# The attention loop of a three-block kernel, written out step by step

### Which function is being tuned?

```python
x = x + 0.5 * ffn_block(layernorm(x))   # attention with a 64-wide latent, then one of 4 experts per token
x = x + attention(layernorm(x))         # causal attention, 16 heads of 8, with a shared rotary part of 32
x = x + 0.5 * ffn_block(layernorm(x))
```

```python
scores = jnp.einsum('bhqd,bhkd->bhqk', q, k) / np.sqrt(HEAD_DIM)
scores = jnp.where(causal, scores, -jnp.inf)
attn = jax.nn.softmax(scores, axis=-1)
out = jnp.einsum('bhqk,bhkd->bhqd', attn, v)...
x = x + out @ Wo.T
top = jnp.argmax(rmsnorm(x) @ gate_w.T + gate_b, axis=-1)   # one expert per token
x = x + expert[top](rmsnorm(x))
```

### What does the change do?

`attention_steps` now calls `step(t, t % 2)` for every `t` from the first to the last with a Python number. The hardware loop and its two-step body are gone; the order of the work within a step and from step to step is as before. Wherever the code asks `isinstance(t, int)` or `isinstance(b, int)`, it now always has a number, and the values of the waits are constants.

```diff
             start = s["first"] + s["first_at"] // SLOTS + s["ahead"]
-            full = s["first"] + s["last_at"] // SLOTS, s["first"] + B + s["first_at"] // SLOTS
-            full = full[0] + (full[1] - full[0]) % 2, full[1]
+            stop = s["first"] + B + s["last_at"] // SLOTS
             begin(eng, s)
-            for t in range(start, full[0]):
-                step(t, t % 2)
-            with eng.Fori(0, (full[1] - full[0]) // 2) as i:
-                for n in range(2):
-                    step(2 * i + (full[0] + n), (full[0] + n) % 2)
-            stop = s["first"] + B + s["last_at"] // SLOTS
-            for t in range(full[1], stop):
+            for t in range(start, stop):
                 if after is None or t < stop - AHEAD:
                     step(t, t % 2)
                     continue
```

### Where does the old version spend its time?

One profiled execution on the slowest core, in us unless ns is written; L12 is line 12 of the kernel. 1 busy time (PEld: TensorE's weight loads), 2 busy tenths in 40 slices (PEclk: granted clock), 3 DMA queues, 4 the chain that ended last, 5 costly groups with the idle time before them and its releaser, 6 DMA issues. The chain is left out here.

```text
span 2903.1 us, 65588 instructions
## 1 busy us (share of the span) xinstructions
PE 2405.7 (83%) x18143; PEld 1312.9 (45%) x18207; DVE 1816.1 (63%) x7878; ACT 1676.1 (58%) x2766; POOL 1762.0 (61%) x2114
## 2 busy tenths in 40 slices
PE   1689887888985957999999999958998898899498
PEld 0244444344444843444444545523444344444287
DVE  3678776777852226666666666547786787787122
ACT  1267776676762433655555555535776676677344
POOL 6578877797643454444434443366887797784344
PEclk9999999999997977999999999968999999999699
DMA  2233423342414847565555555223333343332276
GB/s 71 68 90 80 101 64 83 81 93 72 94 36 155 246 123 149 106 128 113 125 115 118 118 112 119 55 51 88 79 85 89 74 92 74 78 84 59 90 235 187
DMA packets 229141, 296.12 MB, mean 102 GB/s; under 512 B 25220, under 2 KB 193611, under 8 KB 219632
## 3 DMA queue, kind: packets, MB, share of 16 engines
q1 hardware_dynamic: 217024, 264.45, 39.2%
q0 software_dynamic: 11392, 27.36, 2.8%
q10 hardware_dynamic: 432, 0.92, 0.1%
HBM read 211.03 MB, written 83.97 MB: 102 GB/s over the span
## 5 line engine op out<-in xcount | busy, mean ns | idle before, releaser
L1427 DVE CUSTOM_DVE_ANT_0 masked<-ps_max,con 128x512 bf16<-128x512 f32 (+3 forms) x3072 | 1396.5, 487 | 588.3 <-PE ps_max L1159 494.2
L829 ACT ACTIVATE probs<-ps_scores 128x1024 f32<-128x1024 f32 x960 | 973.3, 1020 | 526.0 <-PE ps_scores L1141 260.2
L1159 PE MATMUL ps_max<-kstack,qstack 112*128 112x512 bf16 (+3 forms) x3072 | 792.5, 314 | 149.0 <-DVE mx L1427 129.8
L626 POOL TENSOR_SCALAR_AFFINE_SELECT probs<-probs 128x512 f32<-128x512 f32 x768 | 479.0, 639 | 559.0 <-ACT probs L829 557.5
L1141 PE MATMUL ps_scores<-qstack,kstack 113*128 113x512 bf16 (+3 forms) x3072 | 677.4, 303 | 39.8 <-ACT probs L829 21.7
L1159 PEld LDWEIGHTS ps_max<-kstack,qstack 112*128 112x128 bf16 x3072 | 265.4, 101 | 643.1 <-DVE mx L1427 496.8
L1181 PE MATMUL ps_pv<-probs,vones 128*18 128x512 f32 (+3 forms) x6144 | 544.7, 447 | 5.8 <-POOL probs L626 4.8
L1141 PEld LDWEIGHTS ps_scores<-qstack,kstack 113*128 113x128 bf16 x3072 | 280.3, 98 | 188.1 <-ACT probs L829 50.9
L1427 DVE DVE_READ_ACCUMULATOR2_ANT mx<- 128x1 f32 x3072 | 253.4, 83 | 0.1
L1144 PE MATMUL ps_scores<-qrope,krope 128*128 128x384 bf16 (+3 forms) x960 | 247.7, 295 | 0.0
L1181 PEld LDWEIGHTS ps_pv<-probs,vones 128*18 128x18 f32 x6144 | 124.8, 97 | 240.9 <-issue 207.5
(11 more groups left out here) (158 smaller groups left out, 3026.1 us busy)
## 6 DMA issues: line engine op xcount, KB each, us to landing
probs<-wexp_dram SPq DMA_DIRECT2D x70, 578.0 KB
kstack<-k_dram SPq DMA_DIRECT2D x576, 64.0 KB
q_dram<-qparts SPq DMA_DIRECT2D x48, 384.0 KB, 2.5
k_dram<-kparts SPq DMA_DIRECT2D x48, 384.0 KB, 2.6
qstack<-q_dram SPq DMA_DIRECT2D x96, 192.0 KB
tok<-sorted_dram SPq DMA_DIRECT2D x70, 257.0 KB, 3.2
qstack<-r_dram SPq DMA_DIRECT2D x64, 256.0 KB
kstack<-r_dram SPq DMA_DIRECT2D x64, 256.0 KB
```

The lines of the kernel that those rows point to most:

```text
L626: last = pool.affine_select(out=v, in_=v, compare_op=ALU.is_ge, fill=0.0, base=0, pattern=[[0, 4], [1, P]], channel_multiplier=-1)
L829: act.activation(probs[quad % 2][:, piece, :], ps_scores[c % 2][:, :], ACT.Exp, scale=s["scale"])\
L1159: last = pe.matmul(ps[:, k * width:(k + 1) * width], qstack[par][0:s["krows"], h + k, i * P:(i + 1) * P], kstack[par][0:s["krows"], h + k, ...
L1427: last = dve.tensor_tensor_reduce(masked[n % 2][:, k * width:(k + 1) * width], ps_max[n % 2][:, k * width:(k + 1) * width], const("mask")[ ...
```

### How fast was the old version?

| | before |
|---|---|
| time, median of 3 runs | 2895.42 us (2893.24 to 2906.18) |
| the profiled execution, its own time | 2905.18 us |
| its span | 2903.1 us |
| mean granted TensorE clock | 0.939 of full speed |
| instructions | 65588 |
| PE busy | 2405.7 us (83%) |
| DVE busy | 1816.1 us (63%) |
| ACT busy | 1676.1 us (58%) |
| POOL busy | 1762.0 us (61%) |
| instruction queues q8 and q14 | 293 packets, 3.39 MB |
| share of "issue" in the chain that ended last | 4% |

### Faster or slower?

Change in run time: -3.1%.

The written-out kernel takes 2808.7 us (median of 4 runs, 2804.5 to 2813.18) against 2895.88 us (median of 4) beside it. The ratio is 0.9693, with a 95% interval of 0.9664 to 0.9721, so it is about 3% faster. The two profiled executions show the same kernels with spans of 2903.1 and 2805.6 us, 97.5 us apart; that execution of the kernel before was one of its longer ones.

What follows compares the result with a forecast made beforehand. PE was taken to set the pace where the change acts. 8 jumps (80 to 96 us) and 5 jumps (15 us) give 95 to 111 us, in the middle 103: 2895 - 103 = 2792 us, range 2762 to 2825 us.

Steps and rivals of the forecast that it cites:

- PE (or another engine) gets its next instructions late: At the loops' jumps back: all engines nearly or fully idle at 358 and 458 us, read as instructions arriving late.
- 8 jumps at 10 to 12 us give 80 to 96 us: First and third stage: 8 jumps back, rounds of 100 us against 88 us for two steps, save 80 to 96 us.
- 5 jumps of the second stage at 3 us give 15 us: Second stage: PE loses about 1.8 us, then about 1.1 us more at clock 0.72; 5 jumps save 15 us.
- all 13 holes lie on the path: All three stages: every engine stands still in the holes, so the whole 95 to 111 us comes off the time.
- the register arithmetic costs nothing apart from the jumps: Looped steps: the register arithmetic for the waits goes away with the jumps and by itself saves nothing.
- straight code might be fetched too slowly, 2952 us; the written-out steps at 44 us speak against it: Rival: 32 written-out steps each wait 5 us for code, adding 57 us, 2952 us; chance of slower 0.04.

### Why was the prediction right, and what was off?

The prediction was 2792 us, with a range of 2762 to 2825 us; measured were 2808.7 us, 87 us less than before and not 103. The direction and the main mechanism held: the loops' jumps back leave an engine without instructions. The engine was named wrongly for 8 of the 13 jumps, the price of a jump was mis-sized, and some of its arguments rested on rows that don't say what was read in them.

**The main cause: VectorE (DVE) stops at every jump back of its loop, and in the first and third stage the whole kernel waits for it.** With the steps written out on DVE alone and loops left on all other engines, the kernel took 2832.5 us against 2902.5 us beside it, 70 us of the gain. With all engines but DVE written out it took 2900.4 us: no gain. Most of the rest is in the second attention stage, 19 us, where DVE and TensorE (PE) both stop.

**Step: "PE (or another engine) gets its next instructions late".** Right as to the jump, off as to the engine for 8 of the 13 jumps. It was read from stretches in which all engines were idle, and such a stretch can't say which engine began. The waits do: at 465 us DVE had waited 8.85 us for nothing in the profile, while PE had waited 8.53 us for DVE. The trace has DVE's jump back at 456.12 us. Its next instructions came late because the kernel's own transfers were in flight: from 458 to 463 us the DMA queues carried stack loads (the transfers that fill `qstack` and `kstack`) alone, the first instruction packet came at 463.01 us, and DVE went on at 464.96 us. With those loads cut to one row each, the DVE stops in these two stages fell from 5.7 to 8.9 us to 2.8 to 3.1 us; with the loops' bodies beginning 8 slots later, where DMA is quiet, to 2.2 to 2.4 us. The same number of jumps at the old place kept 6.4 to 7.2 us. The Trainium skill, "Runtime: NRT & Kernel Launch", section "Instruction fetch mechanics", says of this: "Branching breaks sequential prefetch", and that a jump to code outside the two blocks held has to wait for a transfer. For DVE the traces agree, with stops of 1.9 to 8.9 us at the jumps back, and 2.0 us of idle time without a cause in the profile in the whole written-out kernel. For PE they show more than two blocks held: from 400 to 600 us its written-out steps take 12 packets of 16.4 KB in 4.5 steps, so a body of two steps takes five or more, and in the loop PE jumps back at 452.7 and 552.8 us with none fetched.

**Why DVE and not another engine.** In the first stage DVE's is the only loop body that is fetched anew: from 400 to 600 us no packet came on PE's queue q8, and with DVE written out the other queue, q14, carried 7 packets, no more than DVE's own straight code needs. The other four streams jump back as often, with their code still there, and wait for DVE.

**Step: 8 jumps at 10 to 12 us give 80 to 96 us.** Mis-sized, though only just: 78.5 us is below the 80 to 96. The first stage is 40.1 us shorter, the third 38.4 us: 78.5 us, or 9.8 a jump. The 12 us are 100 us a round less 88 us for two steps, both read from stretches 4 or 12 us wide. By the starts of DVE's instructions two steps last 88.8 us, and by its jumps back the rounds last 96.9 to 100.1 us, 98.4 on average, 9.6 more. The price has two parts: the stop itself, 7.3 and 7.0 us on average in the two stages, and 2.6 to 2.7 us more in which the engines fill up again and PE works at a granted clock of 0.50, the lower level (1.2 GHz). Behind the stop at 458 us the kernel before has this stretch (the last three numbers are the granted clock, the DMA share and GB/s); the rows of the prediction show 0.66 and 0.96, and not the half that was read in them:

```profile
466.00:470.00 4.00, 3.91 (x28) 1.79 (x29) 2.90 (x26) 1.02 (x1) 0.64 (x1) 0.50 0.00 0
```

The price doesn't fall with the stop in proportion. With the stack loads cut, stops of 3.0 us still cost 5.1 to 6.1 us; with the jump moved by 8 slots, stops of 2.3 us cost 5.1 and 6.5 us.

**Step: 5 jumps of the second stage at 3 us give 15 us.** Nearly right: 19.3 us, 3.9 a jump. What was not foreseen is that DVE's stop (4.2 to 4.5 us) and PE's (1.8 to 2.4 us) stand side by side there, and that each alone keeps the stage at its old length: 766.3 us with DVE alone written out, 769.6 us with DVE alone looped, against 766.5 before and 747.2 after.

**Step: all 13 holes lie on the path.** The result is right: the three stages give back 97.8 us of a span that is 97.5 us shorter. The reason given, that every engine stands still in them, holds for 8 of the 13. In the second stage POOL was busy for 3.58 of the 4 us that were read.

**Step: the register arithmetic costs nothing apart from the jumps.** Right. With 4,516 instructions fewer on the four other engines the time stayed at a ratio of 1.000 (0.998 to 1.002). For DVE a looped step of the first stage lasts 44.4 us (500.48 to 544.88 us) and a written-out one as long (389.14 to 433.50 us in the kernel after).

**Step: straight code might be fetched too slowly, 2952 us; the written-out steps at 44 us speak against it.** It did not happen: steps follow one another every 44 us across the old jumps. But the evidence was luck. The stretches at 298 and 342 us don't lie in written-out steps. DVE's register operations of the loop begin at 268.7 us and its first jump back is at 357.0 us, so both lie in the loop's first round. What written-out code adds is the fetching of PE's code in the first stage, 12 packets against none from 400 to 600 us, and the steps there are no longer for it.

**What stays between 103 and 87 us.** The terms above come to 98 us in the profiled pair, 5 us less than forecast. The rest is the level of the kernel before: its profiled execution took 2905.18 us, while the median beside the kernel after was 2895.88 us (single runs 2893 to 2906 us). The length of the stops varies from jump to jump, and it may be what spreads those runs; no run shows that.

**Why the second stage's stops depend on the code ahead of it.** When the first stage's loop had one round fewer and two more written-out steps, the second stage, looped as before, took 747.3 us, with DVE stops of 1.9 to 2.1 us and none of PE. By the Trainium skill, "Runtime: NRT & Kernel Launch", section "Instruction fetch mechanics", instructions are fetched in blocks of 16 KiB. The traces agree for q8 (16.4 KB packets); on q14, DVE's, they have 8.2 KB. They also show what the shift did. For PE the body was fetched anew in each round in the kernel before (36 packets on q8 from 1300 to 1700 us) and kept with the shift (none). For DVE one register operation followed each jump after 2.8 to 3.0 us, and in the kernel before it then waited for a second packet and went on at 5.2 to 5.5 us; with the shift it went on at 2.9 to 3.1 us, with the first packet alone. With all engines but DVE written out, where DVE's own code lies as before, it again waited for two. All this speaks for where a body lies in the stream's code as the cause. It is argued, and not shown by a kernel that moves the code alone, and why PE's body is kept in one place and not in the other stays open.

### What carries over to other kernels?

In a loop on several engines, look for a hole once a round, and ask the waits which stream waited for nothing, and the instruction queues whose code is fetched in each round: here a jump back cost 10 us where it met bulk transfers, 5 to 6.5 us in the same stages without them, and 0 to 4 us in the second stage. Where writing out is too long, fewer and longer rounds, or a body that begins where DMA is quiet, bring part of it back: with three jumps each in the first and third stage, moving them by 8 slots was worth 25 us (2872.7 to 2847.3 us). Writing out one stream can be enough: DVE's alone brought 70 us of some 90. Fetching the written-out code took 12% more bytes here, and its steps are as long as the looped ones between two jumps.

### What did the runs show of the hardware?

- A loop body can be kept from round to round or be fetched again, stream by stream. In the first stage PE's took no packet from 400 to 600 us, DVE's was fetched anew; in the second stage PE's took 36 packets from 1300 to 1700 us, and none when the code ahead of it was longer.
- DVE and PE stopped at a jump back where their bodies were fetched again, DVE at all 13 jumps and PE at the 5 of the second stage; at its 8 others PE did not.
- Instruction packets come in two sizes, 16.4 KB on q8 (2.39 MB in 146) and 8.2 KB on q14 (1.40 MB in 171). With DVE alone written out q14 fell from 172 to 134 packets and q8 stayed at 121, so DVE's come through q14.
- With little traffic the first packet begins 1.0 to 1.3 us after DVE's jump back, with stack loads in flight 3.5 to 6.9 us after it.
- Stops of DVE of 2.2 to 2.4 us were followed by a granted clock of 0.50 at four of six jumps and left it at 1.00 at the other two. One of 3 us brought it to 0.50 in the next 4 us.
- Two streams that stop side by side hide each other: in the second stage, taking away one stop, of either engine, gave nothing.
